# Activation tables loaded by hand in a two-layer kernel: Ln and Exp from one set, sigmoid written as tanh

## The chip, the cores and the metric

The kernel runs on one core of a Trainium2 chip. The metric is the device time of one execution in microseconds (us); the median of three runs is given. The engines are TensorE (PE in the rows), VectorE (DVE), ScalarE (ACT), GpSimd (POOL) and SyncE (SP, which issues the DMAs). They run their own programs in order and wait for each other through semaphores.

## The reference

Two transformer-like layers over x of shape (2, 1024, 128), in fp32, each with a modulation by `silu(c) @ wmod`:

```
for layer in 0, 1:
    h = layernorm(x) * (1 + ca) + sa;   x = x + ga * attn(h)
    h = layernorm(x) * (1 + cb) + sb;   x = x + gb * ffn(h)

layer 0 attn: conv(ln(x)) added; pooled cumulative q, k times v of ln(x) added; gelu MLP of ln(x) added
layer 0 ffn:  x1 = x + silu(pointwise(depthwise conv));  top 2 of 8 silu experts with softmax weights;
              h = rmsnorm(x1 + moe);  h + gelu MLP(h)
layer 1 attn: 32 query heads on 16 key heads, ALiBi, causal softmax
layer 1 ffn:  top 2 of 8 routing, then twice:
    ctrl = gelu(ctx @ w1 + b1) @ w2 + b2        (shared one and two routed ones)
    alpha, gate = sigmoid(..);  beta = softplus(..)
    v = alpha * v - beta * (x - mu);  x_next = x + 0.1 * gate * v
    x = x + sigmoid(gelu(x_next @ wh1) @ wh2) * (gelu(x_next @ wf1) @ wf2) * weight
```

A norm needs 1 / sqrt(variance + eps); the softmax of two weights needs 1 / (1 + exp(difference)).

## The kernel before, in words

The kernel is written engine by engine, with every semaphore placed by hand, so the order on each engine is the order of the code. Activations lie transposed, features on the 128 partitions and the 2048 tokens along the free dimension, in four chunks of 512 tokens (`NC = 4`). PSUM is used as eight banks of 512 columns.

There are eight norms: index 0 to 6 of `norms` and `RMS`, run in the order 0, 1, 2, 3, 4, RMS, 5, 6. In `norm` TensorE multiplies each chunk by a centering matrix (line 971), ScalarE squares it (line 439), TensorE averages the squares over the partitions into banks 4 to 7 (line 974), and ScalarE makes 1 / sqrt as exp(-0.5 * ln(variance + eps)): Ln of all four chunks (line 442), then Exp of all four (line 445). VectorE multiplies and applies scale and bias in `norm_tail` (lines 642 and 644), chunk by chunk. Behind norm 1 stands the convolution (line 1004 on TensorE), behind 2 the q and k products (1009, 1010), VectorE's scans (689, 694) and the v products (1013), behind 3 the Gelu layer (1023), behind 4 the pointwise convolution (1040) with Silu (466), behind RMS the small Gelu layer (1081, 484, 1084), behind 5 the transfer of the V weights and the attention, behind 6 the last stage. In norms 3, 5 and 6 the consumer waits for all four chunks.

Before the attention VectorE makes small constants in a chain (lines 668 to 677), ahead of `norm_tail(1)` in its program.

The last stage runs eight rounds, n = 0 to 7 (two iterations over four chunks). Per round ScalarE runs `halt_sigmoid(n - 2)`, `controls(n)` (sigmoid for gate and alpha, Relu and Abs for the softplus), `refine_gelu(n - 1)` (lines 586 and 589), `hidden_gelu(n + 1)` (line 556, five Gelu) and `softplus_log(n)` (Exp at line 580, Ln at 582, 1536 columns). TensorE runs `controls(n)`, `refine_up(n - 1)` (lines 1249 and 1255; the second product of 1255 waits for the Gelu of line 586), `hidden(n + 1)` (1215) and `refine_down(n - 1)` (1263, 1268). VectorE runs `mask_hidden(n + 1)` (903), `integrate(n)` (914 to 936) and `refine(n - 1)` (943, 944).

ScalarE evaluates its functions from a loaded table set. In the kernel before no line loads one: the toolchain puts a load ahead of each activation whose function the loaded set lacks, and takes a set for it by itself. In the built program 62 loads stand on ScalarE; each is ahead of the wait of the activation that needs it, so it runs as soon as the activation before it has ended.

Of the kernel before, what the change touches and what calls it, by code (L numbers as in the profile page):

```python
# [8 lines left out]
ALU = mybir.AluOpType  # L9
# [42 lines left out]
def program(nc, a, out, ctx):  # L52
# [23 lines left out]
    small = sb("small", [P, 64])  # L76
    slope8 = sb("slope8", [P, Q_HEADS])
# [351 lines left out]
    def _(act):  # L429
        A = nc.scalar.activation  # L430

        def norm(n):
            for c in range(NC):
                if n == RMS:
                    act.wait_ge(sem("moe_added"), c + 1)
                    A(ch(sq, c), ch(t2, c), ACT.Square).then_inc(sem("norm_sq"), 1)
                else:
                    act.wait_ge(sem("norm_centered"), NC * n + c + 1)
                    A(ch(sq, c), bank[c], ACT.Square).then_inc(sem("norm_sq"), 1)
            for c in range(NC):  # L440
                act.wait_ge(sem("norm_var"), nth(n) + c + 1)
                A(ch(rstd, c), bank[4 + c], ACT.Ln, bias=small[:, 24:25] if n != RMS else small[:, 25:26]).then_inc(sem("norm_log"), 1)
            for c in range(NC):
                act.wait_ge(sem("norm_log"), nth(n) + c + 1)
                A(ch(rstd, c), ch(rstd, c), ACT.Exp, scale=-0.5).then_inc(sem("norm_rstd"), 1)

        norm(0)
        act.wait_ge(sem("cols_ready"), 1)
# [4 lines left out]
        A(small[:, 5:6], small[:, 4:5], ACT.Sigmoid).then_inc(sem("shared_w"), 1)  # L453
        for n in range(1, 4):
            norm(n)

        for c in range(NC):
            for e in range(4):
                act.wait_ge(sem("boom_up"), 4 * c + e + 1)
                if c >= 2:  # L460
                    act.wait_ge(sem("boom_down"), c - 1)
                A(act8[:, 4 * (c % 2) + e, :], bank[e], ACT.Gelu, bias=vec("L0_attn_bb", e)).then_inc(sem("boom_gelu"), 1)
        norm(4)
        for c in range(NC):
            act.wait_ge(sem("pw_done"), c + 1)
            A(ch(t1, c), bank[c], ACT.Silu, bias=small[:, 6:7]).then_inc(sem("pw_silu"), 1)
        act.wait_ge(sem("gap0"), 1)
        A(small2(top2, 0), small2(top2, 1), ACT.Exp).then_inc(sem("gap0_exp"), 1)
        for c in range(NC):
            for e in range(E):  # L470
                act.wait_ge(sem("expert_up"), E * c + e + 1)
                if c >= 1 and e == 0:
                    act.wait_ge(sem("expert_weighted"), E * (c - 1) + 1)
                elif c >= 1:
                    act.wait_ge(sem("expert_summed"), (E - 1) * (c - 1) + e)
                A(act8[:, e, :], bank[e % 4], ACT.Silu, bias=vec("L0_ffn_expert_b", e)).then_inc(sem("expert_silu"), 1)
                if c == 0 and e == 3:
                    for t in range(NC):
                        act.wait_ge(sem("routes_turned"), t + 1)
                        A(ch(routes, t)[0:96, :], bank[4 + t][0:96, :], ACT.Copy).then_inc(sem("routes_copied"), 1)  # L480
        norm(RMS)
        for c in range(NC):
            act.wait_ge(sem("ff_down"), c + 1)
            A(t1[0:32, c * CH:(c + 1) * CH], bank[c][0:32, :], ACT.Gelu, bias=vec("L0_ffn_ff_down_b")[0:32, :]).then_inc(sem("ff_gelu"), 1)
        norm(5)
# [57 lines left out]

# [5 lines left out]
        A(small2(top2b, 0), small2(top2b, 1), ACT.Exp).then_inc(sem("gap1_exp"), 1)  # L549
# [8 lines left out]
        def controls(n):  # L558
# [4 lines left out]
            for s in range(3):  # L563
# [3 lines left out]
                A(gate[d][s], bank[bk + 2], ACT.Sigmoid, bias=bias[2])  # L567
# [4 lines left out]
                if n >= NC:  # L572
                    if s == 0 and n > NC:
                        act.wait_ge(sem("alpha_used"), n - NC)
                    A(alpha[:, s, :], bank[bk], ACT.Sigmoid, bias=bias[0]).then_inc(sem("alpha_act"), 1)

        def softplus_log(n):

            act.wait_ge(sem("beta_act"), 3 * n + 3)
            A(absb, absb, ACT.Exp, scale=-1.0).then_inc(sem("sp_exp"), 1)  # L580
            act.wait_ge(sem("sp_exp"), n + 1)
            A(absb, absb, ACT.Ln, bias=1.0).then_inc(sem("sp_log"), 1)

# [7 lines left out]
        def halt_sigmoid(n):  # L591
# [3 lines left out]
            A(halt[n % 2], bank[6], ACT.Sigmoid, bias=small[:, 3:4]).then_inc(sem("halt_ready"), 1)  # L595
# [23 lines left out]
    def _(dve):  # L619
# [56 lines left out]
        dve.wait_ge(sem("shared_w"), 1)  # L676
        link(V.tensor_scalar(small[:, 7:8], small[:, 5:6], -1.0, 1.0, ALU.mult, ALU.add))
# [32 lines left out]
        def best_two(t, logits_ps, bias, gap, gap_exp, rank):  # L710
# [17 lines left out]
            link(V.tensor_scalar(w2, ex, 1.0, None, ALU.add))  # L728
            link(V.reciprocal(w1, w2))
            link(V.tensor_tensor(w2, ex, w1, ALU.mult))  # L730
# [178 lines left out]
        def integrate(n):  # L909
# [5 lines left out]
            if n >= NC:  # L915
                dve.wait_ge(sem("alpha_act"), 3 * (n - NC) + 3)
                V.tensor_tensor(alpha, alpha, over3(v), ALU.mult)
# [4 lines left out]
            if n >= NC:  # L922
                after(V.tensor_tensor(beta, alpha, beta, ALU.subtract), "alpha_used", n - NC + 1)
# [4 lines left out]
            for s in range(3):  # L928
                last = V.tensor_tensor(gate[d][s], gate[d][s], beta[:, s, :], ALU.mult)
# [6 lines left out]
            V.scalar_tensor_tensor(moved[d], gate[d][0], DT, ch(H0, c), ALU.mult, ALU.add).then_inc(sem("inl_done"), 1)  # L936

        def refine(n):

            c = n % NC  # L940
            dve.wait_ge(sem("f2_done"), n + 1)
            dve.wait_ge(sem("halt_ready"), n + 1)
# [397 lines left out]
```

## Time and profile before

| | |
|---|---|
| median of three runs | 1805.48 us (1802.36 to 1808.41) |
| span of the profiled execution | 1798.1 us |
| around the span, against the median | 7.4 us |
| busy: PE, DVE, ACT, POOL | 91%, 62%, 58%, 24% of the span |
| loads of activation tables | 62, each 1283 ns |

The span runs from the first to the last instruction of one profiled execution; its own time outside the profile is not known apart, so it is set beside the median of the runs. Busy shares are means over stages: the attention takes about 1120 us in the middle of the span and has no table load in it; the norms and the feed-forward stages lie around it.

### The profile page before, as it was taken

Reading aid. Unit: us, or ns where it says so; the run is one execution under the profiler, and the core shown is the slowest. Engines: PE = TensorE matmul, PEld = TensorE weight load, DVE = VectorE, ACT = ScalarE, POOL = GpSimd, SP = SyncE. Lnnn points to the kernel's source line nnn. Section 1 sums busy time; section 2 is a strip of 40 time slices with the busy share of each in tenths; the row PEclk is TensorE's granted clock in tenths of the full one; section 3 lists DMA queues with packets and bytes.
Section 4 is the critical chain, followed back from the end, with each engine's and each line's share of the span. In section 5 each row is a group of like instructions: output and inputs, shape, how many; then the busy total and the mean of one; then the engine's idle time right before and its main releaser. Section 6 shows DMA issues by size and latency. Waiting matters only on the chain.

```text
span 1798.1 us, 26200 instructions
## 1 busy us (share of the span) xinstructions
PE 1629.1 (91%) x7190; PEld 883.0 (49%) x7190; DVE 1120.0 (62%) x2681; ACT 1035.2 (58%) x2099; POOL 434.3 (24%) x632
## 2 busy tenths in 40 slices
PE   5759857799999999999999999999999869999994
PEld 3324313355555555555555655555555434344441
DVE  5452853467767767767767767766766455555544
ACT  3334552466666666666666666666666545654444
POOL 2000000233433433433443433443443200000000
PEclk8979988699999999999999999999999989999997
DMA  2000000000000000000000000000000100000000
GB/s 80 0 0 0 1 5 19 3 7 12 17 6 10 16 6 10 14 7 10 12 10 10 6 16 10 6 16 10 6 16 8 46 1 1 0 0 0 1 0 23
DMA packets 53954, 18.99 MB, mean 11 GB/s; under 512 B 43308, under 2 KB 52889, under 8 KB 53913
## 3 DMA queue, kind: packets, MB, share of 16 engines
q1 hardware_dynamic: 53912, 18.49, 3.9%
q8 instruction: 20, 0.33, 0.1%
q14 instruction: 22, 0.17, 0.0%
HBM read 9.04 MB, written 1.05 MB: 6 GB/s over the span
## 4 chain that ended last, share of the span: by engine, by line
PE 83%; ACT 7%; DVE 6%; issue 1%; SPq 1%; DMA 0%; POOL 0%; DVEq 0%; ACTq 0%; POOLq 0%
PE bank L1148 17%; PE bank L1135 15%; PE scores_ps L1109 10%; PE scores_ps L1110 7%; PE bank L1098 7%; PE scores_ps L1239 4%; PE bank L1156 4%; PE bank L1215 3%; PE bank L1239 3%; PE scores_ps L1092 2%; PE scores_ps L971 1%; ACT ot L520 1%; SPq L303 1%; PE scores_ps L1023 1%; PE scores_ps L1051 1%
## 5 line engine op out<-in xcount | busy, mean ns | idle before, releaser
L400 POOL TENSOR_SCALAR AR<-AR,rowinv 128x640 f32<-128x640 f32 (+7 forms) x512 | 381.6, 749 | 684.7 <-DVE rowinv L813 672.3
L808 DVE CUSTOM_DVE_ANT_0 AR<-scores_ps,AR 128x640 f32<-128x640 f32 (+7 forms) x512 | 382.3, 751 | 174.7 <-PE scores_ps L1110 150.7
L506 ACT ACTIVATE AR<-AR,negmax 128x640 f32<-128x640 f32 (+7 forms) x512 | 390.9, 768 | 6.8 <-DVE negmax L808 6.6
L1135 PEld LDWEIGHTS bank<-consts,AR 128*128 128x128 f32 x2304 | 266.1, 141 | 166.1 <-issue 97.7
L1148 PE MATMUL bank<-AR,v_head 128*64 128x512 f32 (+3 forms) x1536 | 332.2, 511 | 0.0
L1135 PE MATMUL bank<-consts,AR 128*128 128x128 f32 x2304 | 319.9, 275 | 1.5 <-ACT AR L530 1.5
L530 ACT ACTIVATE AR<-bank 128x512 f32<-128x512 f32 (+3 forms) x384 | 187.9, 489 | 222.6 <-PE bank L1135 218.4
L838 DVE COPY AR<-bank 128x512 f32<-128x512 f32 (+3 forms) x384 | 212.0, 552 | 82.9 <-PE bank L1135 76.2
L1109 PE MATMUL scores_ps<-k_hi,qA 128*128 128x512 f32 (+3 forms) x384 | 157.6, 410 | 3.4 <-DVE negmax L808 1.9
L1109 PEld LDWEIGHTS scores_ps<-k_hi,qA 128*128 128x128 f32 x384 | 72.3, 188 | 174.8 <-issue 104.1
L1109 PE MATMUL scores_ps<-k_hi,qB 128*128 128x512 f32 (+3 forms) x384 | 136.9, 357 | 0.0
L1110 PE MATMUL scores_ps<-k_lo,qA 128*128 128x512 f32 (+3 forms) x384 | 129.4, 349 | 0.0
L1110 PE MATMUL scores_ps<-k_lo,qB 128*128 128x512 f32 (+3 forms) x384 | 128.9, 348 | 0.0
L903 DVE TENSOR_TENSOR AR<-AR 128x1024 f32<-128x1024 f32 x32 | 37.7, 1223 | 115.8 <-ACT AR L556 115.6
L1148 PEld LDWEIGHTS bank<-AR,v_head 128*64 128x64 f32 x1536 | 76.1, 134 | 64.3 <-issue 64.2
L506 ACT ACTIVATION_READ_ACCUMULATOR AR<-AR,negmax 128x1 f32 x512 | 98.2, 192 | 0.0
L497 ACT ACTIVATE qA<-bank 64x512 fp32r<-64x512 f32 x64 | 37.9, 592 | 93.4 <-PE bank L1098 93.4
L1239 PE MATMUL scores_ps<-AR 128*128 128x512 f32 x192 | 86.4, 591 | 0.0
L813 DVE RECIPROCAL rowinv<-rowsum 128x1 f32<-128x1 f32 x512 | 77.8, 157 | 8.7 <-ACT AR L506 8.7
L500 ACT ACTIVATE k_hi<-bank 128x512 fp32r<-128x512 f32 x64 | 38.2, 597 | 73.6 <-PE bank L1098 73.6
L1109 PEld LDWEIGHTS scores_ps<-k_hi,qB 128*128 128x128 f32 x384 | 72.8, 190 | 12.7 <-issue 5.3
L1098 PE MATMUL bank<-H,wk 128*128 128x512 f32 x128 | 69.6, 626 | 8.2 <-DVE qB L793 5.4
(272 smaller groups left out, 2063.8 us busy)
## 6 DMA issues: line engine op xcount, KB each, us to landing
v_head<-AR SPq DMA_DIRECT2D x32, 256.0 KB, 2.9
wq<-in_L_attn_W_qkv SPq DMA_DIRECT2D x16, 64.0 KB, 1.8
wk<-in_L_attn_W_qkv SPq DMA_DIRECT2D x32, 32.0 KB, 1.8
wo<-in_L_attn_W_out SPq DMA_DIRECT2D x16, 64.0 KB, 1.8
out<-AR SPq DMA_DIRECT2D x4, 256.0 KB, 2.8
AR<-in_L_wmod SPq DMA_DIRECT2D x2, 384.0 KB
AR<-in_L_ffn_expert_w SPq DMA_DIRECT2D x1, 768.0 KB
AR<-in_L_ffn_expert_w SPq DMA_DIRECT2D x1, 512.0 KB
```

The lines of the kernel that those rows point to most:

```text
L400: g.tensor_scalar(probs[c][j][h], probs[c][j][h], rowinv[:, 8 * c + i:8 * c + i + 1], 1.0, ALU.mult, ALU.mult).then_inc(sem("probs_ready"), 1)
L506: A(probs[c][j][h], biased[i % 2][:, 0:width[c][j]], ACT.Exp, scale=-1.0, bias=negmax[:, 8 * c + i:8 * c + i + 1], accum_out=rowsum[:, 8 * ...
L530: A(pt[0][s % 2][:, lo:CH], bank[4][:, lo:CH], ACT.Copy).then_inc(sem("ptA_copied"), 1)
L808: V.tensor_tensor_reduce(out=biased[i % 2][:, 0:n], in0=sp_[:, 0:n], in1=bias_tab[h][:, S - n:S], scale=-HEAD ** -0.5, scalar=3e38, op0=AL ...
L813: V.reciprocal(rowinv[:, 8 * c + i:8 * c + i + 1], rowsum[:, 8 * c + i:8 * c + i + 1]).then_inc(sem("rowinv_ready"), 1)
L838: V.tensor_copy(pt[1][s % 2][:, lo:CH], bank[5][:, lo:CH]).then_inc(sem("ptB_copied"), 1)
L1098: MM(bank[7], wq[:, :] if i < 2 else wk[:, :], ch(H0, 2 * b + i % 2), start=True, stop=True).then_inc(sem("proj_done"), 1)
L1109: MM(dst, q, k_hi[b][:, o:o + m], start=True, stop=False)
L1110: last = MM(dst, q, k_lo[b][:, o:o + m], start=False, stop=True)
L1135: t = nc.tensor.transpose(bank[4 + h][:, j * P:(j + 1) * P], probs[c][j][h][:, s * P:(s + 1) * P], ident)
L1148: t = MM(bank[6][h * HEAD:(h + 1) * HEAD, lo:CH], v_head[b][:, s, :], pt[h][s % 2][:, lo:CH], start=(s == 0), stop=(s == steps[k] - 1))
L1239: last = MM(bank[bk + j], e2[:, p, fs], hid_m[s - 1][p // 2][:, p % 2, :], start=False, stop=(p == 3))
```

## The change

All table loads are written by hand with `preload_act_table_set`, and with that no automatic one is left. One set that has both Ln and Exp serves the norms, the attention's Exp and the softplus. In `norm` Ln and Exp of a chunk follow each other. The sigmoid is written as 0.5 * tanh(0.5 x) + 0.5, and Tanh is taken from the set loaded for Silu or Gelu; the halves move into VectorE's instructions. The softmax of two weights uses the same identity.

```
@@ ScalarE, norm and its callers
             for c in range(NC):
                 act.wait_ge(sem("norm_var"), nth(n) + c + 1)
                 A(ch(rstd, c), bank[4 + c], ACT.Ln, bias=small[:, 24:25] if n != RMS else small[:, 25:26]).then_inc(sem("norm_log"), 1)
-            for c in range(NC):
                 act.wait_ge(sem("norm_log"), nth(n) + c + 1)
                 A(ch(rstd, c), ch(rstd, c), ACT.Exp, scale=-0.5).then_inc(sem("norm_rstd"), 1)
+        def tables(name):
+            nc.scalar.preload_act_table_set(name)
+        LOG_EXP = "natural_log_exp_and_others"
+        tables(LOG_EXP)
         norm(0)
+        tables("silu_and_others")
...
-        A(small[:, 5:6], small[:, 4:5], ACT.Sigmoid).then_inc(sem("shared_w"), 1)
+        A(small[:, 5:6], small[:, 4:5], ACT.Tanh, scale=0.5).then_inc(sem("shared_w"), 1)
+        tables(LOG_EXP)
         for n in range(1, 4):
             norm(n)
+        tables("gelu_and_others")
...
+        tables(LOG_EXP)
         norm(4)
+        tables("silu_and_others")
...
-        A(small2(top2, 0), small2(top2, 1), ACT.Exp).then_inc(sem("gap0_exp"), 1)
+        A(small2(top2, 0), small2(top2, 1), ACT.Tanh, scale=0.5).then_inc(sem("gap0_exp"), 1)
...
+        tables(LOG_EXP)
         norm(RMS)
+        tables("gelu_and_others")
...
+        tables(LOG_EXP)
         norm(5)
...
         norm(6)
+        tables("gelu_and_others")
...
@@ ScalarE, last stage
-                A(gate[d][s], bank[bk + 2], ACT.Sigmoid, bias=bias[2])
+                A(gate[d][s], bank[bk + 2], ACT.Tanh, scale=0.5, bias=half_bias[2])
...
             act.wait_ge(sem("beta_act"), 3 * n + 3)
+            tables(LOG_EXP)
             A(absb, absb, ACT.Exp, scale=-1.0).then_inc(sem("sp_exp"), 1)
             act.wait_ge(sem("sp_exp"), n + 1)
             A(absb, absb, ACT.Ln, bias=1.0).then_inc(sem("sp_log"), 1)
+            tables("gelu_and_others")
...
@@ VectorE
         dve.wait_ge(sem("shared_w"), 1)
+        link(V.tensor_scalar(small[:, 5:6], small[:, 5:6], 0.5, 0.5, ALU.mult, ALU.add))
+        V.tensor_scalar(halves[:, 0:3], col[:, ci["L1_ffn_b_s2"]:ci["L1_ffn_b_s2"] + 3], 0.5, None, ALU.mult)
+        link(V.tensor_scalar(halves[:, 3:4], small[:, 3:4], 0.5, None, ALU.mult))
         link(V.tensor_scalar(small[:, 7:8], small[:, 5:6], -1.0, 1.0, ALU.mult, ALU.add))
         norm_tail(1)
...
-            link(V.tensor_scalar(w2, ex, 1.0, None, ALU.add))
-            link(V.reciprocal(w1, w2))
-            link(V.tensor_tensor(w2, ex, w1, ALU.mult))
+            V.tensor_scalar(w1, ex, -0.5, 0.5, ALU.mult, ALU.add)
+            link(V.tensor_scalar(w2, ex, 0.5, 0.5, ALU.mult, ALU.add))
...
-                V.tensor_tensor(alpha, alpha, over3(v), ALU.mult)
+                V.scalar_tensor_tensor(alpha, alpha, 1.0, over3(v), ALU.add, ALU.mult)
...
-                last = V.tensor_tensor(gate[d][s], gate[d][s], beta[:, s, :], ALU.mult)
+                last = V.scalar_tensor_tensor(gate[d][s], gate[d][s], 1.0, beta[:, s, :], ALU.add, ALU.mult)
...
             c = n % NC
+            dve.wait_ge(sem("halt_ready"), n + 1)
+            link(V.tensor_scalar(halt[n % 2], halt[n % 2], 0.5, 0.5, ALU.mult, ALU.add))
             dve.wait_ge(sem("f2_done"), n + 1)
-            dve.wait_ge(sem("halt_ready"), n + 1)
```

On ScalarE, norm 1 in the program before: the squares of four chunks (scores_ps holds the centered chunks), then Ln from banks 4 to 7, then Exp, each group with a load ahead.

```order
L439 ACTIVATE AR<-scores_ps 128x512 x4
L442 ACT_TABLE_LOAD
L442 ACTIVATE AR<-bank4,small 128x512
L442 ACTIVATE AR<-bank5,small 128x512
L442 ACTIVATE AR<-bank6,small 128x512
L442 ACTIVATE AR<-bank7,small 128x512
L445 ACT_TABLE_LOAD
L445 ACTIVATE AR<-AR 128x512 x4
```

The same place after the change, from the load to the second chunk.

```order
L448 ACT_TABLE_LOAD
L440 ACTIVATE AR<-scores_ps 128x512 x4
L443 ACTIVATE AR<-bank4,small 128x512
L445 ACTIVATE AR<-AR 128x512
L443 ACTIVATE AR<-bank5,small 128x512
```

One load is left, it stands ahead of the squares, and each Exp follows its own Ln; in norms 2, 3 and 6 no load stands at all.

On ScalarE, a round of the last stage before: the Gelu of `refine_gelu` (output ot, then AR), the five of `hidden_gelu`, the softplus, the sigmoid of halt.

```order
L586 ACT_TABLE_LOAD
L586 ACTIVATE ot<-bank,col 128x512
L589 ACTIVATE AR<-bank,col 128x512 x2
L556 ACTIVATE AR<-bank,col 128x512 x5
L580 ACT_TABLE_LOAD
L580 ACTIVATE AR<-AR 128x1536
L582 ACT_TABLE_LOAD
L582 ACTIVATE AR<-AR 128x1536
L595 ACT_TABLE_LOAD
L595 ACTIVATE AR<-bank,small 128x512
```

The same round after.

```order
L602 ACTIVATE ot<-bank,col 128x512
L605 ACTIVATE AR<-bank,col 128x512 x2
L569 ACTIVATE AR<-bank,col 128x512 x5
L448 ACT_TABLE_LOAD
L595 ACTIVATE AR<-AR 128x1536
L597 ACTIVATE AR<-AR 128x1536
L448 ACT_TABLE_LOAD
L611 ACTIVATE AR<-bank,halves 128x512
```

The loads ahead of the first Gelu and between Exp and Ln are gone; the one behind Ln now brings the Gelu set.

On VectorE, the end of the chain of small constants ahead of `norm_tail(1)`, before (mod holds the modulation, small the constants).

```order
L673 SCALAR_TENSOR_TENSOR small<-mod 128x2
L674 TENSOR_SCALAR small<-small 128x2
L675 TENSOR_TENSOR mod<-small 128x2
L677 TENSOR_SCALAR small<-small 128x1
L642 TENSOR_TENSOR AR<-scores_ps,AR 128x512
```

And after.

```order
L691 TENSOR_TENSOR mod<-small 128x2
L693 TENSOR_SCALAR small<-small 128x1
L694 TENSOR_SCALAR halves<-col 128x3
L695 TENSOR_SCALAR halves<-small 128x1
L696 TENSOR_SCALAR small<-small 128x1
L658 TENSOR_TENSOR AR<-scores_ps,AR 128x512
```

Three instructions more stand ahead of the first multiplication of norm 1.

## Rows read from the trace of the kernel before

**Rows 1.** The page's chain of waits: shares of the span by engine.

```profile
PE 83%; ACT 7%; DVE 6%; issue 1%; SPq 1%; DMA 0%; POOL 0%; DVEq 0%; ACTq 0%; POOLq 0%
```

**Rows 2.** Windows: stretch, length, busy us of five engines, granted clock, DMA share, GB/s.

```profile
52.10:55.30 3.20, 3.20 (x5) 1.35 (x4) 2.93 (x6) 0.00 (x0) 0.00 (x0) 0.50 0.00 0
162.80:168.00 5.20, 5.20 (x6) 2.15 (x7) 3.34 (x6) 1.45 (x2) 0.00 (x0) 0.50 0.00 0
400.00:1400.00 1000.00, 994.70 (x5281) 589.95 (x5280) 712.21 (x1997) 656.24 (x1528) 383.53 (x514) 1.00 0.04 11
1565.00:1567.00 2.00, 2.00 (x4) 0.63 (x2) 0.00 (x0) 0.96 (x2) 0.00 (x0) 0.50 0.00 0
```

**Rows 3.** Timeline, ScalarE, norm 2: start, us, line, operation, [idle before, releaser].

```profile
70.82 0.60 ACT L439 ACTIVATE AR<-scores_ps 128x512 f32<-128x512 f32 x1 [0.26 <-PE scores_ps L971]
71.44 1.28 ACT L442 ACT_TABLE_LOAD   x1
72.73 2.42 ACT L442 ACTIVATE AR<-bank,small 128x512 f32<-128x512 f32 x4
75.17 1.28 ACT L445 ACT_TABLE_LOAD   x1
76.47 2.19 ACT L445 ACTIVATE AR<-AR 128x512 f32<-128x512 f32 x4
```

**Rows 4.** Timeline, VectorE, behind norm 2.

```profile
81.40 0.55 DVE L644 TENSOR_SCALAR AR<-AR,col 128x512 f32<-128x512 f32 x1
...
88.25 0.75 DVE L697 SCALAR_TENSOR_TENSOR AR<-scores_ps,col,AR 128x512 f32<-128x512 f32 x1 [1.69 <-PE scores_ps L1013]
```

**Rows 5.** Timeline, TensorE, norm 2 and behind norms 2 and 4.

```profile
70.62 3.60 PE L974 MATMUL bank<-AR,consts 128*128 128x512 f32 x8
78.46 1.29 PE L1009 MATMUL scores_ps<-AR 128*128 128x512 f32 x2 [4.24 <-DVE AR L644]
...
162.77 13.17 PE L1040 MATMUL scores_ps<-AR 128*128 128x512 f32 x24 [4.24 <-DVE AR L644]
```

**Rows 6.** Timeline, all engines, round 5 of the last stage.

```profile
1634.26 1.28 ACT L586 ACT_TABLE_LOAD   x1
...
1636.30 1.13 PE L1255 MATMUL bank<-AR 128*128 128x512 f32 x2 [2.44 <-ACT ot L586]
```

**Rows 7.** Waits: who waited for whom, us in total, times, longest.

```profile
DVE AR L903 <- ACT AR L556: 115.6, 14, 19.4
...
PE bank L1255 <- ACT ot L586: 14.5, 7, 2.4
```

**Rows 8.** Groups by line, ScalarE: busy us, mean ns of one, idle before.

```profile
L442 ACT ACTIVATE AR<-bank,small 128x512 f32<-128x512 f32 x32 | 19.7, 688 | 1.8 <-PE bank L974 1.7
L445 ACT ACTIVATE AR<-AR 128x512 f32<-128x512 f32 x32 | 17.5, 617 | 0.1
```

**Rows 9.** Timeline, all engines, norm 1.

```profile
47.02 0.15 DVE L677 TENSOR_SCALAR small<-small 128x1 f32<-128x1 f32 x1
...
50.32 0.69 DVE L642 TENSOR_TENSOR AR<-scores_ps,AR 128x512 f32<-128x512 f32 x1 [3.15 <-ACT AR L445]
...
51.65 15.70 PE L1004 MATMUL scores_ps<-AR 128*128 128x512 f32 x32 [4.31 <-DVE AR L644]
```

**Rows 10.** Timeline, all engines, the RMS norm.

```profile
242.18 1.28 ACT L445 ACT_TABLE_LOAD   x1
...
245.68 1.28 ACT L484 ACT_TABLE_LOAD   x1
...
248.49 1.98 PE L1084 MATMUL bank<-AR 32*128 32x512 f32 x4
```

**Rows 11.** The chain of waits in order of time, behind the second router.

```profile
1461.26 1.28 ACT L556
```

**Rows 12.** Timeline, ScalarE, round 7.

```profile
1764.59 1.28 ACT L582 ACT_TABLE_LOAD   x1
```

**Rows 13.** Groups by line and shape, VectorE: busy us, mean ns of one, idle before.

```profile
L936 DVE SCALAR_TENSOR_TENSOR AR<-AR,H 128x512 f32<-128x512 f32 x4 | 2.8, 693 | 0.1
```

More of the change, by code:

```diff
@@ L76, in program @@
     small = sb("small", [P, 64])
+    halves = sb("halves", [P, 4])
     slope8 = sb("slope8", [P, Q_HEADS])
@@ L548, in _ @@
         act.wait_ge(sem("gap1"), 1)
-        A(small2(top2b, 0), small2(top2b, 1), ACT.Exp).then_inc(sem("gap1_exp"), 1)
+        A(small2(top2b, 0), small2(top2b, 1), ACT.Tanh, scale=0.5).then_inc(sem("gap1_exp"), 1)
         def hidden_gelu(n):
@@ L566, in controls @@
                 bias = [vec("L1_ffn_b_s2", j) if s == 0 else 0.0 for j in range(3)]
-                A(gate[d][s], bank[bk + 2], ACT.Sigmoid, bias=bias[2])
+                half_bias = [halves[:, j:j + 1] if s == 0 else 0.0 for j in range(3)]
+                A(gate[d][s], bank[bk + 2], ACT.Tanh, scale=0.5, bias=half_bias[2])
                 A(posb[d][:, s, :], bank[bk + 1], ACT.Relu, bias=bias[1])
@@ L574, in controls @@
                         act.wait_ge(sem("alpha_used"), n - NC)
-                    A(alpha[:, s, :], bank[bk], ACT.Sigmoid, bias=bias[0]).then_inc(sem("alpha_act"), 1)
+                    A(alpha[:, s, :], bank[bk], ACT.Tanh, scale=0.5, bias=half_bias[0]).then_inc(sem("alpha_act"), 1)
         def softplus_log(n):
             act.wait_ge(sem("beta_act"), 3 * n + 3)
+            tables(LOG_EXP)
             A(absb, absb, ACT.Exp, scale=-1.0).then_inc(sem("sp_exp"), 1)
@@ L594, in halt_sigmoid @@
                 act.wait_ge(sem("integrated"), n - 1)
-            A(halt[n % 2], bank[6], ACT.Sigmoid, bias=small[:, 3:4]).then_inc(sem("halt_ready"), 1)
+            A(halt[n % 2], bank[6], ACT.Tanh, scale=0.5, bias=halves[:, 3:4]).then_inc(sem("halt_ready"), 1)
         hidden_gelu(0)
@@ L922, in integrate @@
             if n >= NC:
-                after(V.tensor_tensor(beta, alpha, beta, ALU.subtract), "alpha_used", n - NC + 1)
+                after(V.scalar_tensor_tensor(beta, alpha, 0.5, beta, ALU.mult, ALU.subtract), "alpha_used", n - NC + 1)
             else:
@@ L934, in integrate @@
             link(V.tensor_tensor(gate[d][0], gate[d][0], gate[d][2], ALU.add))
-            V.scalar_tensor_tensor(moved[d], gate[d][0], DT, ch(H0, c), ALU.mult, ALU.add).then_inc(sem("inl_done"), 1)
+            V.scalar_tensor_tensor(moved[d], gate[d][0], 0.5 * DT, ch(H0, c), ALU.mult, ALU.add).then_inc(sem("inl_done"), 1)
         def refine(n):
             c = n % NC
+            dve.wait_ge(sem("halt_ready"), n + 1)
+            link(V.tensor_scalar(halt[n % 2], halt[n % 2], 0.5, 0.5, ALU.mult, ALU.add))
             dve.wait_ge(sem("f2_done"), n + 1)
-            dve.wait_ge(sem("halt_ready"), n + 1)
             after(V.scalar_tensor_tensor(moved[n % 2], bank[7], vec("L1_ffn_b_f2"), halt[n % 2], ALU.add, ALU.mult), "f2_read", n + 1)
```

## The prediction, made before the changed kernel ran

> **What bounds the kernel now.** I read the chain of waits first, to learn which engine's work stands between start and end, and then the stages in order of time. TensorE makes 83% of the chain and ScalarE 7% [rows 1]. Most of TensorE's share is the attention, which the change leaves alone: between 400 and 1400 us TensorE is busy for 994.70 of 1000 us, ScalarE for 656.24 [rows 2]. So what can be won lies in the 300 us before and the 370 us after it, and there in the stretches in which TensorE stands and waits for ScalarE. Of these I looked up two kinds: the norms, and the Gelu ahead of line 1255 in the last stage.
>
> A norm, seen in the third of the eight (index 2) [rows 3]: a table load for Ln, four Ln, a load for Exp, four Exp. The two loads take 1.28 us each, at 71.44 and 75.17, and the first Exp starts at 76.47. VectorE scales the four chunks behind it, the last until 81.40 + 0.55 = 81.95 [rows 4]; TensorE starts the next product at 78.46 after 4.24 us of idleness [rows 5]. In the last stage the load of line 586 fills the end of every wait: from 1634.26 to 1635.54, the Gelu, TensorE again at 1636.30 after 2.44 us [rows 6]. That wait comes 7 times and sums to 14.5 us [rows 7].
>
> **What a load costs.** A switch removed on the path gives back 75.17 + 1.28 to 76.47, so 1.28 plus a gap of 0.02 us on each side: 1.30 us [rows 3]. The switches on the path, as the parts below find them, are 24: two in each of norms 1 to 6, one in the RMS norm, one at the second router, one in round 0 and one in the softplus of round 0, seven of line 586, one between the last Exp and Ln. At 1.30 they are 31 us of the sum; the rest comes from the new order of Ln and Exp and from the clock. (The Trainium skill's "ScalarE: Activation LUTs", section "What ACT_TABLE_LOAD costs", has 1283 ns for the load and about 1380 ns of drain besides, 2.66 us for a switch; by that figure the 24 would be an estimated 64 us. Of this the trace shows the 1283 ns, and between Ln and Exp it leaves no room for such a drain, so the row decides.)
>
> The built program has 26 loads where 62 stood. The count matters less than the place: a load that moves into time in which ScalarE waits anyway, as those ahead of the squares do, counts like one that goes, and one that goes from such time counts for nothing.
>
> **The norms.** New order: Ln and Exp of a chunk in turn, no load among them; the load stands ahead of the squares. Ln takes 0.69, Exp 0.62 [rows 8]. The Exp now waits for its own Ln, so the overlap between those two is lost; I add a hand-off. The trace has no such wait. The nearest row is ScalarE to TensorE: 1636.30 less 1635.54 less 0.69 is 0.07 [rows 6]; I take 0.06, bounds 0 and 0.26, the gap ahead of a square that waits for TensorE [rows 3]. Exp still overlaps the next Ln; four in 2.19 with the last at 0.62 are 0.52 apart [rows 3, 8]. A chunk thus takes 0.69 + 0.06 + 0.52 = 1.27 us.
>
> Norm 2: the variance product starts at 70.62, eight passes in 3.60 [rows 5], so the first pair of passes is readable near 71.7. Ln starts there, not at 72.73. The last Exp ends at 71.7 + 4 x 1.27 + 0.1 = 76.9; VectorE (0.69 + 0.03 + 0.55 a chunk, and quicker than ScalarE's 1.27 by little) ends at 78.15 in place of 81.95: 3.8 us. The first chunk comes out at 74.35, and TensorE's next product starts 4.1 us earlier than 78.46.
> - Norms 3, 5 and 6 have the same pattern, and their consumer waits for the last chunk (the Gelu layer, the transfer of the V weights, the weight preparation of the router): 3 x 3.8 = 11.4.
> - Norm 2: VectorE's scans follow its last chunk: 3.8; behind them VectorE waits 1.69 us for a V product that stood behind eight slowed ones [rows 4]. With TensorE starting 4.1 earlier and not slowed, that is gone too: 5.5.
> - Norm 1: VectorE has small work until 47.17. The change turns one instruction of it into four (0.15 each with a gap, so 0.6 more), and the scaling can't start before 47.75, although by norm 2's pattern it could at 50.32 - 4.1 = 46.2. It started at 50.32 [rows 9]: 2.6.
> - Norm 4: the 24 passes of line 1040 start 4.1 earlier [rows 5].
> - The RMS norm: its Ln wait for TensorE, so the first load was covered. The second, at 242.18, and the queue of Exps go; the load for Gelu (245.68) stays. The first Gelu moves from 246.98 to near 244.6 and its end to 245.3, where line 1084 starts in place of 248.49 [rows 10]: 3.0.
> - Norm 0 gives nothing: what follows it waits for the weights.
>
> Sum 11.4 + 5.5 + 2.6 + 4.1 + 3.0 = 26.6.
>
> **The clock.** TensorE's granted clock is 0.50 (the 1.2 GHz level) in 52.1 to 55.3 and in 162.8 to 168.0 [rows 2], right behind the idle times of 4.31 and 4.24 us [rows 5, 9]; the 24 passes of line 1040 take 13.17 us for it, where at 0.43 each they take 10.3. After the change TensorE's idle time there is 158.53 to 158.7 in norm 4 and 1.7 us in norm 1. In the last stage it falls three more times, as at 1565 to 1567 [rows 2], each time behind a wait that ends with such a load, 2.1 us in the mean [rows 7]; each drop costs half of 3.2 us. These waits become 1.3 us shorter. I count 2.6 for norm 4 (all of it), 1.2 for norm 1 (1.6 at most) and 4.0 of 4.8 for the last stage: 7.8 us, bounds 0 and 14, the upper with the start of line 1023 and of the router kept at full clock as well.
>
> **The softmax of two weights.** Tanh needs no table beside the one that is loaded for Silu or Gelu. In the first router ScalarE's loads lie under VectorE's work; VectorE's three dependent instructions become two, of which only one is waited for: two small ones less, of 0.15 [rows 9], 0.3 us. In the second the load behind the small Exp (1461.26) delays the first Gelu of the hidden layer: 1.3 [rows 11].
>
> **The last stage** (n counts its eight rounds).
> - The load ahead of the next Gelu in round 0 goes, of the same kind as in [rows 11]: 1.3.
> - Round 1 waits for the softplus of round 0; one of its three loads goes, and the Gelu's: 2.6 at most, 1.3 at least; I take 1.8, as the product before the Gelu then ends last.
> - Rounds 2 to 6 lose the load of line 586: 5 x 1.3 = 6.5. TensorE's wait of 2.44 us becomes 1.15 [rows 6].
> - Round 7 loses it too, and the load at 1764.59 between the last Exp and Ln [rows 12], which VectorE and then everything waits for: 2.6.
> Sum 12.2.
>
> Costs here: TENSOR_TENSOR becomes SCALAR_TENSOR_TENSOR with a number as scalar, 0.69 us at 512 columns as line 642 shows [rows 9], 0.693 at the same size [rows 13]. Nothing, with a bound of 0.4 us in the last round if 1536 columns behave otherwise. The halving of halt adds one VectorE instruction a round, below 0.69, behind the waits for halt and ahead of that for line 1268. VectorE waits 115.6 us in 14 waits for the Gelu of line 556 [rows 7], so it is covered; in the last round TensorE's own product covers it, and 0.5 us is its price if not. The load for Gelu behind Ln replaces the one for the sigmoid, at the same place.
>
> **Sum.** 26.6 + 7.8 + 0.3 + 1.3 + 12.2 = 48.2 us. The profiled execution spans 1798.1; the median of three runs is 1805.48, so 7.4 us lie around the span, and I leave them. 1805.5 - 48.2 = **1757.3 us**, a span of 1750.
>
> **Rivals.**
> - *The clock does not follow.* TensorE drops as often, only elsewhere, since idle times remain. The 7.8 and the 1.7 of norm 2 go: 1767. For it: norm 1 keeps 1.7 us, and 2.1 us were enough in the last stage. Against it: the largest term follows from an idle time that all but vanishes. 0.17.
> - *The hand-off is dear.* If Exp waits 0.26 us for its Ln, each chunk costs 0.2 more, in six norms four chunks: 5 us, 1762. For it: no row shows such a wait. With the first rival 1772. 0.10.
> - *More clock.* Boom and router also start at full clock: 1750. For it: the idle times before them shrink by 3.8 and 1.6 us. Against it: about 4 and 3 us are left. 0.13.
> - *Slower, by the attention.* Its 512 Exps now read from the set with Ln in it. If each took 0.1 us longer and TensorE, which has next to no slack, had to wait for it, 51 us would come back, and from 0.1 us on the kernel is slower: 1808. Against it: nothing in the trace ties an activation's time to its set, and ScalarE rests for a third of the attention [rows 2]. 0.02.
> - *A load costs more than its row.* If each of the 24 held as much again hidden in the activations around it, 31 us more would go: 1726. Against it: Ln and Exp follow their loads at full pace [rows 3]. By the Trainium skill's figure above this would be so. 0.01.
> - *The change does nothing*, since loads are prefetched: 1805. They are, where ScalarE idles, but in the rows above the load ends last. 0.01.
>
> **Chances.** The forecast, 1752 to 1763, has 0.56. The range for 8 in 10 goes from the case with more clock to the two poorer ones: 1746 to 1769. Faster by over 0.3% (5.4 us, about what a measurement of this kernel can tell) 0.96, within it 0.02, slower 0.02.
>
> **What would show it.** 26 loads; Ln and Exp 1.27 us a chunk; VectorE's scaling in norm 1 starting right behind its small work; line 1040 in 10.3 us at a clock of 1.00; waits of about 1.15 us before line 1255 in the later rounds; no load between the last Exp and Ln. It is wrong if Exp waits longer for Ln, if the clock still falls in norms 1 and 4, or if the rounds find another wait behind the load.

## The result, and the profile after

The changed kernel takes 1753.07 us (median of 4 runs, 1752.73 to 1756.07), the kernel before beside it 1803.92 (4 runs, 1799.78 to 1808.41): a ratio of 0.9715, 95% interval 0.9694 to 0.9736. That is 4.2 us below the forecast of 1757.3 and inside its range. The profiled execution spans 1750.9 us, 47.2 less than that of before; the sum of the prediction was 48.2.

The page's chain of waits answers to [rows 1]: ScalarE falls from 7 to 4%, VectorE rises from 6 to 8.

```profile
PE 84%; DVE 8%; ACT 4%; issue 1%; SPq 1%; DMA 0%; POOL 0%; DVEq 0%; ACTq 0%; POOLq 0%
```

The groups by line hold all loads of ScalarE (count, busy us, mean ns): 26, as built.

```profile
L448 ACT ACT_TABLE_LOAD x26 | 33.4, 1283 | 1.2 <-PEq L1347 0.7
```

Norm 2 on ScalarE, timeline after, against [rows 3]: Ln (line 443) and Exp (445) of a chunk follow each other.

```profile
69.38 0.69 ACT L443 ACTIVATE AR<-bank,small 128x512 f32<-128x512 f32 x1 [0.26 <-PE bank L995]
70.10 0.63 ACT L445 ACTIVATE AR<-AR 128x512 f32<-128x512 f32 x1
70.64 0.67 ACT L443 ACTIVATE AR<-bank,small 128x512 f32<-128x512 f32 x1
```

Exp starts 0.72 us after its Ln started, 0.03 behind its end, and the chunks come 1.23 to 1.26 apart, where 1.27 was forecast. TensorE, timeline after, against [rows 5, 9]: the variances of norm 1, and the first products behind norms 1, 2 and 4.

```profile
47.19 3.60 PE L995 MATMUL bank<-AR,consts 128*128 128x512 f32 x8
51.04 14.01 PE L1025 MATMUL scores_ps<-AR 128*128 128x512 f32 x32 [0.26 <-DVE AR L660]
72.09 1.13 PE L1030 MATMUL scores_ps<-AR 128*128 128x512 f32 x2 [0.17 <-DVE AR L660]
...
146.73 10.57 PE L1061 MATMUL scores_ps<-AR 128*128 128x512 f32 x24 [0.17 <-DVE AR L660]
```

Each of the three waits, 4.31, 4.24 and 4.24 us before, has shrunk to 0.26 or less, and the 24 passes behind norm 4 (line 1061, line 1040 before) take 10.57 us in place of 13.17. A window over them (length, busy us of the engines, granted clock third from the end) shows the full 2.4 GHz level.

```profile
146.70:157.10 10.40, 10.37 (x24) 4.65 (x25) 5.66 (x9) 5.67 (x8) 0.00 (x0) 1.00 0.00 0
```

In the last stage TensorE's wait for the Gelu, 14.5 us in 7 times before [rows 7], is 5.1 in 6 (waits: total, times, longest). In round 7 the load stands ahead of Exp and none between Exp and Ln.

```profile
PE bank L1276 <- ACT ot L602: 5.1, 6, 1.0
```
```profile
1715.03 1.28 ACT L448 ACT_TABLE_LOAD   x1
1716.32 1.49 ACT L595 ACTIVATE AR<-AR 128x1536 f32<-128x1536 f32 x1
1717.84 1.48 ACT L597 ACTIVATE AR<-AR 128x1536 f32<-128x1536 f32 x1
```

To price each part, I set every instruction of the changed profile beside its partner in the profile of before: what a part gave is by how much more it is ahead behind the part than it was ahead of it. The terms came out so:

| term | forecast, us | traces, us |
|---|---|---|
| norm 1 | 2.6 | 4.1 |
| norm 2, with the wait of VectorE behind it | 5.5 | 5.5 |
| norms 3, 5 and 6 | 11.4 | 11.7 |
| norm 4 | 4.1 | 4.1 |
| RMS norm | 3.0 | 2.5 |
| softmax of two weights, both routers | 1.6 | 1.8 |
| last stage | 12.2 | 13.5 |
| clock (the remainder) | 7.8 | 4.0 |
| sum | 48.2 | 47.2 |

The row of the clock isn't read off; it is what the others leave of 47.2 us. The theory at this point: the steps of the norms and rounds are real, the clock gives half of what was counted. The rivals: the order of Ln and Exp is worth nothing beside the loads; a load costs something else than its row; the clock belongs to the execution and not to the program.

### The profile page after: what moved, and what is told of

Its sections match the earlier page's. It is cut to its first block, busy times and chain, and to the rows that moved or that the text cites. A ratio compares the mean times of both kernels' runs of the same rounds, so it can differ in the third digit from the quotient of the medians.

```text
span 1750.9 us, 26174 instructions
## 1 busy us (share of the span) xinstructions
PE 1625.1 (93%) x7190; PEld 884.2 (50%) x7190; DVE 1124.6 (64%) x2690; ACT 990.5 (57%) x2063; POOL 432.4 (25%) x632
## 4 chain that ended last, share of the span: by engine, by line
PE 84%; DVE 8%; ACT 4%; issue 1%; SPq 1%; DMA 0%; POOL 0%; DVEq 0%; ACTq 0%; POOLq 0%
PE bank L1169 17%; PE bank L1156 15%; PE scores_ps L1130 10%; PE scores_ps L1131 8%; PE bank L1119 7%; PE scores_ps L1260 4%; PE bank L1177 4%; PE bank L1236 3%; PE bank L1260 3%; PE scores_ps L1113 2%; PE scores_ps L1072 1%; ACT ot L533 1%; SPq L304 1%; PE scores_ps L992 1%; PE scores_ps L1044 1%
## 5 line engine op out<-in xcount | busy, mean ns | idle before, releaser
L811 DVE TENSOR_TENSOR qA<-bank,qA 64x512 fp32r<-64x512 f32 x64 | 43.8, 684 | 53.7 <-ACT qB L511 53.7
```

## The experiments

Ratios and medians are against the kernel before on the same chip. Three groups of four kernels ran on three chips; the kernel before had medians of 1802.50, 1800.99 and 1803.81 us there, 9 runs each. The changed kernel itself ran again on the first chip and on the third, not on the second.

**The changed kernel again, and the kernel before again.** No edit.

> The changed kernel once more, unchanged. Asked: are the places where its matmuls ran at the half clock fixed by the program or chance of one execution? Theory (the program sets them): the modulation products take 5.0 us again (3.1 before), the variance products of norm 1 start at 47.2 us (within 0.3), the first expert products run 2.7 us longer than before, the median is within 2 us of 1753. Rival (chance): at least one of these three places moves by over 1 us, and the median may move by 1 to 4 us.

> The kernel before once more, for a second profile. If the half clock at the start of the changed kernel's first profile (3.45 us) belonged to that execution and not to the change, the variance products of norm 1 may start anywhere from 43.5 to 47.2 us here too; if the program sets it, they start at 43.7 us again.

> The changed kernel a third time, as the measure on this chip for the two kernels that build on it: 1751 to 1754 us. Its variance products of norm 1 start between 43.5 and 47.2 us, as that place differs between executions.

Measured: 1751.56 us (5 runs, ratio 0.9723, 0.9709 to 0.9736) and 1754.03 (5 runs, 0.9725, 0.9708 to 0.9742); the kernel before 1800.77 (one run, span 1799.0). The timeline of norm 1 in the first repeat: TensorE's variances, ScalarE's first Exp, VectorE's last small operation and first scaling, TensorE's next product.

```profile
43.55 3.60 PE L995 MATMUL bank<-AR,consts 128*128 128x512 f32 x8
...
45.33 0.63 ACT L445 ACTIVATE AR<-AR 128x512 f32<-128x512 f32 x1
...
46.82 0.15 DVE L696 TENSOR_SCALAR small<-small 128x1 f32<-128x1 f32 x1
47.01 0.69 DVE L658 TENSOR_TENSOR AR<-scores_ps,AR 128x512 f32<-128x512 f32 x1
...
48.33 14.01 PE L1025 MATMUL scores_ps<-AR 128*128 128x512 f32 x32 [1.19 <-DVE AR L660]
```

The variances of the first repeat start at 43.55, those of the second at 45.81, those of the changed kernel's first profile at 47.19; the kernel before has 43.74 and, repeated, 44.05:

```profile
44.05 3.60 PE L974 MATMUL bank<-AR,consts 128*128 128x512 f32 x8
```

So where the clock falls in the first 50 us belongs to the execution. Two of the theory's three places moved as the rival has it: the variances, and the modulation products with 2.8 and 4.4 us in the repeats for 5.0. The third stayed: the expert products are slow again. The medians stay within 2.5 us all the same. The first repeat won 3.6 us at the start and had 1.2 left at the end: norm 1 gave 0.9 less, and 1.6 went in the centring products of norm 6, which took 5.29 us for 3.70. And in it the forecast of norm 1 is seen as it was argued: the factor is ready at 45.96, the scaling starts at 47.01 behind the small work, and TensorE waits 1.19 us (1.34 in the second repeat). In the first profile TensorE was late instead and the small work cost next to nothing.

**The norms in their old order, without loads.**

```diff
                 A(ch(rstd, c), bank[4 + c], ACT.Ln, bias=...).then_inc(sem("norm_log"), 1)
+            for c in range(NC):
                 act.wait_ge(sem("norm_log"), nth(n) + c + 1)
```

> The changed kernel with the norms in their old order, the four Ln first and then the four Exp, still without a load in between. Theory (interleaving is part of the gain: the first scaling gets its factor after one Ln and one Exp, 1.35 us, instead of after four Ln and one Exp, 3.05 us): 1.3 to 1.7 us lost in each of norms 1 to 6 and about 1 us in the RMS norm, 9 to 11 us in all, 1762 to 1764 us. Rival (only the loads cost anything, the order is free because VectorE scales more slowly than the factors come): 0 to 2 us, 1753 to 1755 us.

Measured: 1772.56 us (5 runs, 1765.42 to 1776.65; ratio 0.9824, 0.9801 to 0.9848), 21 us above the changed kernel. ScalarE's timeline of norm 2:

```profile
73.53 0.69 ACT L443 ACTIVATE AR<-bank,small 128x512 f32<-128x512 f32 x1 [0.26 <-PE bank L996]
74.39 0.69 ACT L443 ACTIVATE AR<-bank,small 128x512 f32<-128x512 f32 x1 [0.17 <-PE bank L996]
...
76.11 0.69 ACT L443 ACTIVATE AR<-bank,small 128x512 f32<-128x512 f32 x1 [0.17 <-PE bank L996]
76.69 2.17 ACT L446 ACTIVATE AR<-AR 128x512 f32<-128x512 f32 x4
```

The four Ln don't run at ScalarE's pace but at that of the variance products, 0.86 us apart, so the first Exp starts 3.16 us after the first Ln, in the changed kernel 0.72. The traces give the difference of 2.44 in norms 1, 2 and 4, 2.27 in 3, 5 and 6, about 1.5 in the RMS norm: 15.6 us. Theory and rival both had that too small. The rest is 5 us by the medians, and in the trace it is clock: behind norm 4 the 24 passes take 1.66 us more, behind norm 3 the 16 take 10.05 us after a pause of 6.24 where they took 8.80 after one of 3.97.

```profile
119.22 10.05 PE L1045 MATMUL scores_ps<-AR 128*128 128x512 f32 x16 [6.24 <-DVE AR L661]
...
159.34 12.23 PE L1062 MATMUL scores_ps<-AR 128*128 128x512 f32 x24 [2.60 <-DVE AR L661]
```

This trace is of the longest of the five executions, 25.1 us behind the repeat's, and 3.7 of them stand ahead of norm 1's variances (47.29 against 43.55).

**Grouping and loads put back into the norms.**

```diff
+            tables(LOG_EXP)
             for c in range(NC):
                 ...  (Ln)
+            tables(LOG_EXP)
+            for c in range(NC):
                 ...  (Exp)
-        tables(LOG_EXP)      (ahead of the squares, five places)
```

> The changed kernel with the norms' grouping and two loads put back in each norm, one ahead of the four Ln and one between Ln and Exp; the last stage stays as changed. Theory (the norms hold the sum of steps that the trace of after shows in them, 27 to 29 us, and the clock gives little or nothing beside): 1780 to 1783 us, and what is then left to the kernel before, 21 to 24 us, is the last stage, the gaps and the clock. Rival (the clock follows the norms: the shorter pauses are what keeps it up): 33 to 38 us, 1786 to 1791 us.

Measured: 1786.66 us (5 runs, ratio 0.9913, 0.9896 to 0.9930), 35.1 above the changed kernel: the rival's number. The trace gives it for two reasons, though. Up to the second router it is 35.3 us behind the first repeat. Some 27 of them are steps, as the theory has them; 3.7 stand ahead of norm 1's variances, where three profiles of one kernel differ as much:

```profile
47.24 3.60 PE L993 MATMUL bank<-AR,consts 128*128 128x512 f32 x8
```

The other 4 to 5 are the clock behind the pauses that are back. (One load in this kernel is the toolchain's own: with no load by hand ahead of the first square, it put one there.) Norm 2 again:

```profile
75.64 1.28 ACT L451 ACT_TABLE_LOAD   x1
76.94 2.42 ACT L444 ACTIVATE AR<-bank,small 128x512 f32<-128x512 f32 x4
79.38 1.28 ACT L451 ACT_TABLE_LOAD   x1
80.67 2.19 ACT L448 ACTIVATE AR<-AR 128x512 f32<-128x512 f32 x4
```

From the last square's start to the first Exp it is 5.65 us (75.02 to 80.67), without the loads 4.02 (72.67 to 76.69), in the changed kernel 1.58 (68.52 to 70.10). So of the 4.07 us of a norm the two loads are 1.63 and the order 2.44, not 2.6 and 1.4: behind the first load all variances are ready, and the four Ln take 2.42 where they waited 0.86 for each other. The last Ln thus ends only 0.21 later than without loads (4.34 us behind the last square's start in place of 4.13), and of the 1.63 the load ahead of Exp makes 1.42.

**The norms alone.** The kernel before with the new norms; sigmoid, softmaxes, last stage and their loads as before, the loads by hand at the same places.

```diff
+        tables("sigmoid_and_others")
         A(small[:, 5:6], small[:, 4:5], ACT.Sigmoid)
...
             for c in range(NC):
                 A(ch(rstd, c), bank[4 + c], ACT.Ln, ...)
-            for c in range(NC):
                 A(ch(rstd, c), ch(rstd, c), ACT.Exp, scale=-0.5)
```

> The kernel before with the norms alone changed: one table set and Ln and Exp of a chunk behind each other; sigmoid, both softmaxes of two weights, the last stage and all their loads stay as before. Putting grouping and loads back into the norms of the changed kernel cost 35 us. Theory (the norms are worth the same with the old last stage, their share of the clock included): 1766 to 1769 us. Rival 1 (the clock part of those 35 us was chance, the norms hold only their steps, 28 us): 1773 to 1776 us. Rival 2 (the last stage's shorter rounds are needed to keep the clock up): 1778 us or more.

Measured: 1773.65 us (4 runs, 1770.86 to 1775.39; ratio 0.9853, 0.9836 to 0.9869), 27.3 below the kernel before: rival 1's number. By the traces, up to the products of the second router the norms are worth 29.8 us (this profile against that of before; the repeat of the changed kernel against before 30.4), and all behind it 18.6 us (this profile against that repeat; before against it 18.0): the halves add up there. By the medians 27.3 and the 15.8 that the kernel with the old norms is below before make 43 of 51. Part of what lacks is the start of the executions: counted from norm 1's variances to the second router, old norms for new cost 31.6 us with the new last stage (35.3 less 3.7), and new for old give 30.4 with the old one. The rest lies in executions without a profile, and its cause is not shown.

**One load put back in each round, and two.**

```diff
         def refine_gelu(n):
             act.wait_ge(sem("halt_up"), n + 1)
+            tables("gelu_and_others")        (the second kernel: twice)
```

> The changed kernel with one table load put back ahead of the first Gelu of the refinement in every round of the last stage (it loads the set that is loaded already). Theory (a load on the path costs its row of 1.28 us and also the overlap of some 0.13 us that two adjacent activations have): seven of the eight rounds 1.43 us each, the last hidden in its wait, 10.0 us, 1763 us. Rival 1 (its row alone, 1.30 us): 9.1 us, 1762 us. Rival 2 (a switch costs 2.66 us as the Trainium skill's page ScalarE: Activation LUTs, section What ACT_TABLE_LOAD costs, adds up): 18.6 us, 1772 us. Rival 3 (a load of the set already there is dropped or short): 0 to 1 us.

> The changed kernel with two table loads, one behind the other, ahead of the first Gelu of the refinement in every round of the last stage. With one load there the trace showed 1.42 to 1.44 us in each of seven rounds. Theory (1.28 us of load and 0.02 us of gap each, and once 0.13 us because the two activations at its sides no longer overlap): the second load adds 1.29 us a round, 2.72 us a round in all, 19.0 us over the changed kernel, about 1771 us. Rival 1 (each load has a drain of its own): 1.43 us for the second too, 2.86 us a round, 20.0 us; the rounds of the trace tell the two apart. Rival 2 (each switch costs 2.66 us, the sum on the Trainium skill's page ScalarE: Activation LUTs, section What ACT_TABLE_LOAD costs): the second would add that, 4.1 us a round, about 1780 us.

Measured: 1763.28 us (5 runs, ratio 0.9792, 0.9777 to 0.9807) and 1766.18 (4 runs, 0.9809, 0.9793 to 0.9825). The second kernel's trace has 34 loads, as has the first's: two equal loads behind each other were built as one, so it is a repetition, and whether a second load costs 1.29 or 1.43 is open.

```profile
L448 ACT ACT_TABLE_LOAD x34 | 43.6, 1283 | 13.7 <-PE bank L1272 12.4 <-PEq L1349 0.7
```

Both traces show 1.42 to 1.43 us in six rounds and 1.9 in a seventh, where the clock drops as well, and nothing in the eighth: 10.0 us without the drop, the theory's number. With the drop, 1.7 us, it is the 11.7 by which the first kernel's median lies above the repeat's. ScalarE in a late round, with the load and, from the repeat of the changed kernel, without:

```profile
1638.31 0.62 ACT L589 ACTIVATE AR<-scores_ps 128x512 f32<-128x512 f32 x1
1638.95 1.28 ACT L448 ACT_TABLE_LOAD   x1
1640.24 0.69 ACT L603 ACTIVATE ot<-bank,col 128x512 f32<-128x512 f32 x1
```
```profile
1631.10 0.62 ACT L589 ACTIVATE AR<-scores_ps 128x512 f32<-128x512 f32 x1
1631.58 0.71 ACT L602 ACTIVATE ot<-bank,col 128x512 f32<-128x512 f32 x1
```

From start to start 1.93 and 0.48. Two activations overlap by 0.14 us, a load between them ends that: 1.28 and 0.14 and two gaps of 0.01 to 0.02 are 1.45, of which the rounds show 1.43. (The Trainium skill's "ScalarE: Activation LUTs", section "What ACT_TABLE_LOAD costs", has the 1283 ns of this row and a drain of about 1380 ns for each switch to a different set. No run here shows that drain: its sum of 2.66 us would have made 18.6 us of the seven rounds, and the overlap that is lost is a tenth of it.) The load put back here is of the set that is active already. But the loads of line 586 that the change took away did switch sets, and each of rounds 2 to 6 gave 1.43 us for one, before against after.

**The last softplus earlier.**

```diff
             controls(n)
+            if n + 1 == 2 * NC:
+                softplus_log(n)
             if n >= 1:
                 refine_gelu(n - 1)
             if n + 1 < 2 * NC:
                 hidden_gelu(n + 1)
-            softplus_log(n)
+                softplus_log(n)
```

> The changed kernel with one step moved in round 7: ScalarE does the last softplus (load, Exp, Ln, load) ahead of the three Gelu of the refinement of round 6 instead of behind them. Theory (VectorE's last integration waits for this Ln alone, and everything up to the end hangs on it): the Ln ends 2.5 to 2.7 us earlier and the time falls by as much, 1749 us against 1751.6 us of the changed kernel on this chip. Rival (the Gelu, 5.6 us later, make the halting gate of round 6 late, and VectorE waits for that instead): 0 to 1 us slower, 1752 us. Where the clock falls near the end may move either by 1 us.

Measured: 1750.35 us (5 runs, 1748.55 to 1753.20; ratio 0.9725, 0.9709 to 0.9740), which by time can't be told from the changed kernel. VectorE's wait for the last Ln in the first profile of the changed kernel and in this one:

```profile
1719.35 1.76 DVE L940 TENSOR_TENSOR AR<-AR 128x1536 f32<-128x1536 f32 x1 [4.95 <-ACT AR L597]
```
```profile
1717.50 1.76 DVE L942 TENSOR_TENSOR AR<-AR 128x1536 f32<-128x1536 f32 x1 [2.48 <-ACT AR L597]
```

The wait is 2.47 us shorter, and nothing else waits in its place: the gate of round 6 is ready at 1725.24, and VectorE works on the integration until 1730. Up to the start of round 7 this profile runs within 0.25 us of the second repeat's; behind it TensorE's first product of the last refinement comes 2.7 us earlier, and the last transposes 3.3 us. So the step is worth what was forecast in the trace, and the medians, each known to some 3 us, can't show it.

**Products that nobody reads, in three pauses.** First too many, then as many as fit (4, 8 and 8).

```diff
+        def fill(n, times):
+            pe.wait_ge(sem("norm_log"), nth(n) + 1)
+            for i in range(times):
+                MM(bank[4], center, norms[n][0](0), start=True, stop=True)
...
         norm(3)
+        fill(3, 6)       (then norm 5 and norm 6 with 14)
```

> The changed kernel with products that nobody reads put into three pauses of TensorE: 6 behind the variances of norm 3 and 14 each behind those of norms 5 and 6, each as large as a variance product (0.43 us at the full clock), started when the first Ln has read their bank. The pauses are 4.0, 7.4 and 7.7 us, so at the full clock they fit. Theory (pauses are what brings the clock down, and in these three it costs 4 to 6 us behind them): the products behind these norms run at the full clock and the time falls by 4 to 6 us, 1746 to 1748 us. Rival 1 (the clock falls for what lies elsewhere): within 1 us of 1751.6 us. Rival 2 (the clock is down already when the pause begins, the added products take 0.86 us each and run past the pause): 2 to 6 us slower, 1754 to 1758 us.

> The changed kernel with unread products in the same three pauses, now as many as fit: 4 behind the variances of norm 3, 8 each behind those of norms 5 and 6. A product of this size is two records of 0.43 us, 0.86 us at the full clock, which the first count had overlooked (14 of them took 12.2 us in a pause of 7.7 us). Theory (pauses bring the clock down): the work behind the three pauses speeds up as it did there, 1.77 us behind norm 3, 1.7 us behind norm 5, 1.9 us behind norm 6, without the delay of 1.0 and 4.2 us; 4 to 5.4 us less than the changed kernel of the same chip. Rival (only the longer runs of products past the pause held the clock): within 1 us of it.

Measured: 1756.52 us (5 runs, ratio 0.9749, 0.9734 to 0.9763) and 1745.31 (5 runs, 1740.91 to 1746.21; 0.9665, 0.9645 to 0.9684). In the first I had read a row of eight passes as eight products; it is four, 0.86 us each, and the products overran the pause of norm 3 by 1.0 us and those of norms 5 and 6 by 4.3 and 4.2. That is the third number of its expectation for another reason than given there: the clock was up, the products too many. With a count that fits, the kernel is 8.7 us below the changed kernel of the same chip (1754.03), where 4 to 5.4 were forecast. TensorE behind norms 3, 5 and 6, the changed kernel's second repeat and then the fitted one:

```profile
108.92 8.80 PE L1044 MATMUL scores_ps<-AR 128*128 128x512 f32 x16 [3.97 <-DVE AR L660]
...
245.84 29.23 PE L1113 MATMUL scores_ps<-AR,H 128*128 128x512 f32 x64 [7.52 <-DMA AR<-in_L_attn_W_qkv]
...
1419.30 5.49 PE L1214 MATMUL scores_ps<-H,AR 128*32 128x512 f32 x8 [7.73 <-DVE AR L891]
```
```profile
103.12 3.60 PE L1000 MATMUL bank<-H,consts 128*128 128x512 f32 x8
107.26 7.11 PE L1050 MATMUL scores_ps<-AR 128*128 128x512 f32 x16 [0.55 <-DVE AR L660]
...
243.32 27.70 PE L1120 MATMUL scores_ps<-AR,H 128*128 128x512 f32 x64 [0.76 <-DMA AR<-in_L_attn_W_qkv]
...
1414.57 3.62 PE L1222 MATMUL scores_ps<-H,AR 128*32 128x512 f32 x8 [0.87 <-DVE AR L891]
```

Nothing but TensorE's idleness differs: the releasers come at the same distance. The same passes take 1.69, 1.53 and 1.87 us less. So in these three places the pause is what brings the clock down, and filling them was worth 5.1 us where they stand, as forecast. The profile gains 8.1 us in all: 0.9 of the 5.1 was lost again at the start of the attention, and about 1.5 us each came from the start of this execution and from the centring products of norm 6, which no added product precedes. Whether these two gains belong to the change is not shown; in the first profile of the changed kernel the centring products were as quick.

**All together.** The last softplus first, `fill` with 4, 8 and 8, the four small VectorE operations behind norm 1, and 6 and 2 unread products in round 7.

```diff
-        dve.wait_ge(sem("shared_w"), 1)      (with its four operations)
         norm_tail(1)
+        dve.wait_ge(sem("shared_w"), 1)
...
+                if j and n == 2 * NC - 2:
+                    pe.wait_ge(sem("alpha_act"), 3 * NC)
+                    for i in range(6):
+                        MM(bank[0], center, Xc(0), start=True, stop=True)
```

> All that the runs point to at once: the changed kernel with the last softplus ahead of the last refinement's Gelu, the four small VectorE operations behind norm 1 instead of ahead of it, the fitted unread products in the pauses of norms 3, 5 and 6, and 6 and 2 more of them in the two pauses of TensorE in round 7. Theory: 2.6 to 3.2 us from the softplus, 0 to 0.6 us from the small operations, 4 to 5.4 us from the three pauses, about 2 us from the full clock in the last refinement; 9 to 11 us less than the changed kernel of the same chip, 1741 to 1744 us. Rival (what one place gains the next pause's clock takes back): 0 to 4 us less.

Measured: 1738.21 us (5 runs, 1736.66 to 1743.55; ratio 0.9637, 0.9620 to 0.9654), 15.8 below the changed kernel of its chip and more than the 9 to 11 forecast. Its profile is of the longest of its five executions, and there it is 10. TensorE's timeline: the last refinement's first product and the last transposes.

```profile
1722.97 1.98 PE L1280 MATMUL bank<-AR 128*128 128x512 f32 x2 [3.70 <-DVE AR L958]
...
1733.68 3.44 PE L1349 MATMUL scores_ps<-consts,X 128*128 128x128 f32 x16 [2.49 <-DVE X L978]
```

The first is 9.5 us ahead of the repeat on that chip (1732.42), the second 10.1 (1743.75). But the two passes still take 1.98 us, not 1.02: before them TensorE waited 3.70 us again, so the two products there were too few and of this the forecast 2 us came to 0.6. What carried the median below the profile's gain is not in this profile.

## Why the prediction came out as it did

- **Norms 2 to 6: as argued.** A chunk takes 1.23 to 1.26 us, VectorE's last scaling ends 3.9 us earlier behind the variances, line 697's wait of 1.69 is gone, and the 24 passes of line 1040 start 4.1 earlier. The rival of a dear hand-off is out: it took 0.03 us.
- **Norm 1: another path in the first profile, as argued in the repeats.** The small work was forecast to set the start of the scaling, for 2.6 us. It did in the repeats (waits of 4.31 and 1.19 us, so 3.1 in the first; 3.0 in the second); in the first profile TensorE was later than it, and 4.1 were won and 3.45 lost to the clock ahead of it.
- **"At 1.30 they are 31 us of the sum" is wrong as a split.** In each of six norms the two loads make 1.63 us together, not 2.60, since the one ahead of Ln runs mostly while Ln would wait anyway, and the order makes 2.44 (2.27 where the last chunk counts). The term of 3.8 was right because it was read off the place where Ln could start, not off the count.
- **The last stage: 13.5 for 12.2,** since a load costs 1.43 there and not 1.30, seven times, and round 1 gave 2.1 for 1.8. The row of the load alone doesn't show the overlap that it takes away.
- **RMS norm: 2.5 for 3.0.** Its Ln wait for the variance products, and these ran longer at the half clock, 6.43 us in place of 5.62. In the kernel with the norms alone they took 5.71, and the RMS norm gave 3.0: the step was right, the clock took from it.
- **The clock: 4.0 for 7.8, the term that failed.** Norm 4's 2.6 came as forecast (1.00 where 0.50 stood), norm 1's came with 1.7 for 1.2, and the last stage's drops went too (1.5 to 1.7 us each in rounds 0, 2 and 3): 9.0 us where 7.8 were counted. What failed is that I counted only where it stops falling, and put at nothing what happens elsewhere. There it takes more than it gives, 5.0 us: in the first profile it costs 3.45 at the start, 2.7 in the expert loop, 1.6 in the mask phase behind the second router, 1.2 in the centring products of norm 3 and 0.9 in the last refinement, and it gives 1.4 behind norm 3 and 0.9 to 1.4 at each of three other places. The first is chance of the execution; the drops in the expert loop (2.3) and in the mask phase (1.6) recur in both repeats. Summed up the same way the clock is worth about 6 and 4 us there. So the rival on which the clock drops elsewhere is half of the truth.
- **The time around the span.** I left 7.4 us around it, the median of before less its span. The two changed profiles and the repeat of before have 1.8 (1752.73 less 1750.9, 1800.77 less 1799.0). The profiled execution of before was simply 5.6 us faster than its median. Measured against the profile, 1798.1 + 1.8 - 48.2 gives 1751.7, and the changed profile's execution took 1752.73. That this is so near is luck: in the sum the clock was 3.8 us too high and the other terms together 2.8 too low.
- **Attention: no change,** as forecast. TensorE is busy for 994.02 of the 1000 us between 400 and 1400, against 994.70 [rows 2], and its 512 Exps (line 506, then 519) take 768 ns in the mean before and after, so the rival of a slower attention is out.

What stays open: what decides where the clock falls in the first 50 us, and why the norms are 27 us by one median and 35 by another, of which the traces explain 4.

## What to carry to other kernels

A table load on the path costs its row and the overlap of its two neighbours; where products trickle in, the order of the functions can matter more than the load (2.44 us against 1.63 in a norm here), and one set that holds both lets each chunk go through at once. Price a change of the clock by what TensorE does in every pause of the kernel, not only in those that the change shortens, and look at a second profile before counting any of it. A pause that can't be removed can be filled: with 20 unread products this kernel ran 8.7 us faster, of which the traces show 5.1 behind the pauses themselves.

## What the runs showed of the hardware that was not expected

- Sixteen passes behind norm 3 took 7.11, 8.80, 10.05 and 10.18 us after pauses of 0.55, 3.97, 6.24 and 7.88 us; at the full clock they are 6.9 by their 0.43 each.
- Two equal table loads one behind the other became one, while a load of the set that was active already was kept and took its full 1.28 us.
- The four Ln of a norm wait for TensorE's 0.86 us a product; of the 1.28 us of a load ahead of them all but 0.21 is hidden in that.
